# Attended values as one product a head, with the transposed probabilities as weights

## The chip, the cores and the metric

The kernel runs on one core of a Trainium2 chip. The metric is the device time of one execution in microseconds, as the median of several runs. The core's engines are named as in the profile: PE (TensorE, its matmuls), PEld (TensorE, its weight loads), DVE (VectorE), ACT (ScalarE), POOL (GpSimd) and SP (SyncE, here a DMA queue).

## What is computed

Eight batches of 128 tokens with 512 features go through four blocks, each with a residual that is scaled by the tanh of a gate: an autocorrelation attention, a feed-forward net with one hidden unit chosen in each group of 32, a latent cross attention with 16 heads of 32 features, and a feed-forward net by heads on permuted features. The change concerns the third block:

```python
C_q = Q @ Wq_d
C_kv = K @ Wkv_d
CqWqk = (C_q @ W_qk).reshape(b, n, H, LKV)
scores = jnp.einsum('bnhl,bkl->bhnk', CqWqk, C_kv) / jnp.sqrt(LKV)
attn = jax.nn.softmax(scores, axis=-1)
V_up = (C_kv @ Wv_u).reshape(b, nkv, H, HD)          # H = 16, HD = 32
out = jnp.einsum('bhnk,bkhd->bnhd', attn, V_up)
...
x = x + jnp.tanh(g_xattn[1]) * out.reshape(b, n, H * HD)
```

## The kernel before

The kernel is written engine by engine, with semaphores set by hand. It is a software pipeline over the batches: step t works on the first attention of batch t (called a in the code), the first feed-forward net of batch t - 1 (b) and the latent attention of batch t - 2 (c). Steps 0 and 1 fill it and also load and split the large weights; steps 2 to 7 hold all three parts and are called steady here; step 8 is a drain without part a; `last_step` does the latent attention of the last batch between products of the last block (`head_up`, `head_down`), whose inputs are gathered by a permutation from scratch memory and whose results are scattered to the output. The order of the work on each engine is the order in which its program lists the calls (PE: `step` from L894, `last_step` from L981; ACT from L597; DVE from L1229).

One batch of the latent attention goes like this. The scores of four heads at a time (L831, k = 0 to 3) lie in bank 2 or 3 with the tokens of the query on the partitions. DVE takes the negated maxima (L1169), ACT the exponentials and their sums (L560), PE turns each head's 128 x 128 probabilities (`probs_T`, by `turn`, L693), and ACT copies them to `prT` (L567). In `attended` (L838 to L846) each head is then one product with 32 columns of the values `va` as weights and the head's 128 columns of `prT` streamed. Four heads take the four strips of 32 partitions of bank 2, so the result has features on the partitions. ACT copies it to `attT` (L571; `attT` is another name for the tile `x2n`, which is how the profile prints it). `attended_T` (L848) turns it in four transposes into bank 3, with tokens on the partitions, and signals `c_attT`. DVE's `divided` (L1172) takes the reciprocals of the sums, waits for `c_attT` and multiplies bank 3 by them; `third_residual` (L1183) adds the result to `x2`. `result_T` (L852) turns that for the last block.

Around it PE's steady step lists: `probs_T(3)`, `weight_coefficients` (L736), `attended`, `hidden(3)` (the last 256 hidden units, L774), `attended_T`, `mixed` (L741), `ffn_out(2)` (L794), `hidden_T(3)`, `result_T(0)`, `ffn_out(3)`, `result_T(1)`. On DVE the division stands behind `masked_hidden(3)` (L1148), which waits for `hidden(3)`, and ahead of `first_residual` (L1110), which waits for `mixed`. In the last step DVE and not ACT copies the attended values (L1315), and PE runs `turn_over` around the products: matmuls on constants (L881) whose results nobody reads. `third_normalise` (L1222) writes `x2n` for the next batch and waits for `c_attT` of the batch before, since `attT` is the same tile.

The products in question are of 32-bit floats, and the trace shows each of them as two weight loads and two matmuls.

Of the kernel before, what the change touches and what calls it, by code (L numbers as in the profile page):

```python
# [12 lines left out]
ACT = mybir.ActivationFunctionType  # L13
AX = mybir.AxisListType.X

P = 128
NB = 8
D = 512
CT = D // P
# [5 lines left out]
LQ, LKV, NH, HD = 64, 32, 16, 32  # L25
RG = 4
# [72 lines left out]
def build(nc, x, ctx_v, ctx_t, gates, c1r, c2r_in, w1_in, w2_in, wq_in, wqk_in, wkv_in, wv_in, up_in, down_in,  # L99
          perm, fwd_in, inv_in, ident_in, desc_in, out, scratch):  # L100
    es = ExitStack()
    with es:
# [5 lines left out]
        def sig(name, per=1, base=0):  # L108
            return Signal(es.enter_context(nc.semaphore(name)), per, base, s_const)
# [56 lines left out]
        qT = sb("qT", [P, CT, P])  # L166
        ctxT = qT
        va = sb("va", [P, D])
        attT = x2n
        nsmax = sb("nsmax", [P, HG, RG])  # L170
        probs_all = sb("probs_all", [P, 2 + HG, D])
        pr = probs_all[:, 0:2, :].rearrange("p n (r t) -> p n r t", r=RG)
# [82 lines left out]
        c_cqp = sig("c_cqp")  # L255
# [10 lines left out]
        c_exp = sig("c_exp", HG)  # L266
        c_pTp = sig("c_pTp", HG)
        c_pT = sig("c_pT", HG)
        c_pv = sig("c_pv")
        c_pvs = sig("c_pvs")  # L270
        c_attT = sig("c_attT", 1, 1)
        c_rs = sig("c_rs")
        c_att = sig("c_att")
# [201 lines left out]
        def _(act):  # L475
# [90 lines left out]
                act.wait_ge(*c_st.upto(s - 1))  # L566
                act.activation(prT[:, k, :], bank[2 + k % 2][:], ACT.Copy).then_inc(c_pT.sem, 1)  # L567

            def attended(s):
                act.wait_ge(*c_pv.upto(s))  # L570
                act.activation(attT, bank[2][:], ACT.Copy).then_inc(c_pvs.sem, 1)  # L571

            def result(n, s, late):

                at = s * P - PARTS[late][0]
# [21 lines left out]
            def step(t, par, a, b, c):  # L597
                sa, sb_, sc = t, t - 1, t - 2
                fill = t if t < 2 else None
                if b:  # L600
                    ffn_T(sb_)
                if b:
                    gate_high(sb_)
                if c:
                    attention_T(sc)
                if a:
                    context_copies(sa)
                if c:
                    latents(sc)
                if fill == 0:  # L610
                    split(*range(0, 1))
                if fill == 0:
                    split(*range(1, 2))
                if b:
                    hidden_T(0, sb_)
                if fill == 0:
                    split(*range(2, 3))
                if c:
                    queries(sc)
                if a:  # L620
                    correlations(sa)
                if c:
                    values(sc)
                if a:
                    delay_exps(sa)
                if fill == 0:
                    split(*range(3, 5))
                if fill == 0:
                    split(*range(5, 6))
                if fill == 1:  # L630
                    split(*range(9, 10))
                if c:
                    probs(0, sc)
                    probs(1, sc)
                if fill == 1:
                    split(*range(10, 11))
                if c:
                    probs_T(0, sc)
                    probs_T(1, sc)
                if fill == 1:  # L640
                    split(*range(11, 12))
                if b:
                    hidden_T(1, sb_)
                if fill == 1:
                    split(*range(12, 13))
                if c:
                    probs(2, sc)
                    probs(3, sc)
                if a:
                    weights_T(sa)  # L650
                if c:
                    probs_T(2, sc)
                if fill == 0:
                    split(*range(6, 9))
                if c:
                    probs_T(3, sc)
                    attended(sc)
                if fill == 1:
                    split(*range(13, 16))
                if b:  # L660
                    hidden_T(2, sb_)
                if fill == 1:
                    split(*range(16, 17))
                if b:
                    hidden_T(3, sb_)
                if c:
                    result(0, sc, not a)
                if not a:
                    gelu(0, 0, 2)
                if c:  # L670
                    result(1, sc, not a)
                if not a:
                    gelu(0, 2, 4)
# [15 lines left out]
        def _(pe):  # L689
            def turn(dst, src, n, done):  # L690

                for k in range(n):
                    m = pe.transpose(dst[:, k * P:(k + 1) * P], src[:, k * P:(k + 1) * P], ident[:])  # L693
                m.then_inc(done.sem, 1)
# [143 lines left out]
            def attended(s):  # L838

                pe.wait_ge(*c_pT.upto(s))  # L840
                for k in range(HG):
                    for r in range(RG):
                        h = RG * k + r
                        m = pe.matmul(bank[2][HD * r:HD * (r + 1), k * P:(k + 1) * P], va[:, HD * h:HD * (h + 1)],  # L844
                                      prT[:, k, r * P:(r + 1) * P], start=True, stop=True)
                m.then_inc(c_pv.sem, 1)  # L846

            def attended_T(s):  # L848
                pe.wait_ge(*c_pvs.upto(s))
                turn(bank[3], attT, CT, c_attT)  # L850

            def result_T(n, s):  # L852
                if n == 0:
# [24 lines left out]
            def turn_over(n, b):  # L878

                for _ in range(n):  # L880
                    pe.matmul(bank[b][:], desc[:, 0:P], desc[:], start=True, stop=True)  # L881
# [12 lines left out]
            def step(t, par, a, b, c):  # L894
                sa, sb_, sc = t, t - 1, t - 2
                if b:
                    ffn_T(sb_)
                if a:
                    context_coefficients(sa)
                if b:  # L900
                    gate_1(sb_)
                if c:
                    attention_T(sc)
                if b:
                    gate_2(0, sb_)
                if c:
                    latents(sc)
                if b:
                    hidden(0, sb_)
                    gate_2(1, sb_)  # L910
                if a:
                    query_coefficients(sa)
                if c:
                    queries(sc)
                    values(sc)
                if b:
                    hidden_T(0, sb_)
                if a:
                    correlations(sa)
                if b:  # L920
                    hidden(1, sb_)
                if c:
                    scores(0, sc)
                if b:
                    gate_2(2, sb_)
                if c:
                    scores(1, sc)
                if b:
                    ffn_out(0, sb_)
                    hidden(2, sb_)  # L930
                if c:
                    probs_T(0, sc)
                if a:
                    weights_T(sa)
                if c:
                    probs_T(1, sc)
                if b:
                    hidden_T(1, sb_)
                    gate_2(3, sb_)
                if c:  # L940
                    scores(2, sc)
                if c:
                    scores(3, sc)
                if b:
                    ffn_out(1, sb_)
                if c:
                    probs_T(2, sc)
                if b:
                    hidden_T(2, sb_)
                if c:  # L950
                    probs_T(3, sc)
                if a:
                    weight_coefficients(sa)
                if c:
                    attended(sc)
                if b:
                    hidden(3, sb_)
                if c:
                    attended_T(sc)
                if a:  # L960
                    mixed(sa)
                if b:
                    ffn_out(2, sb_)
                if b:
                    hidden_T(3, sb_)
                if c:
                    result_T(0, sc)
                if b:
                    ffn_out(3, sb_)
                if not a:  # L970

                    pe.wait_ge(s_wd.sem, 16 * (CT + 1))
                    head_up(0)
                if c:
                    result_T(1, sc)
                if t == 1:

                    pe.wait_ge(s_wc.sem, 16 * 3)
                    pe.wait_ge(s_lo.sem, NPIECES)

            def last_step(sc):  # L981
# [26 lines left out]
                turn_over(2, 6)  # L1008
                attended(sc)
                turn_over(2, 6)  # L1010
                attended_T(sc)
                turn_over(4, 6)
                result_T(0, sc)
                head_up(3)
                head_down(2)
# [23 lines left out]
        def _(dve):  # L1039
# [180 lines left out]
                normalise(1, x1n, x1[par], b_rstd, b_xn, s)  # L1220

            def third_normalise(s):  # L1222
                dve.wait_ge(*c_attT.upto(s - 1))
                normalise(2, x2n, x2[:], c_rstd, c_xn, s)

            def head_normalise(s):
# [65 lines left out]
            def last_step(sc):  # L1292
# [18 lines left out]
                softmax_shift(3, sc)  # L1311
                probs_T(2)
                probs_T(3)
                dve.wait_ge(*c_pv.upto(sc))
                dve.tensor_copy(attT, bank[2][:]).then_inc(c_pvs.sem, 1)  # L1315
                divided(sc)
                third_residual(sc)

# [64 lines left out]
```

## Time and profile before

| | before |
|---|---|
| median of 3 runs | 451.19 us (450.89 to 451.62) |
| profiled execution | 452.21 us |
| its span | 450.4 us |
| PE matmuls busy | 400.4 us (89%) |
| PE weight loads busy | 279.6 us (62%) |
| DVE busy | 330.3 us (73%) |
| ACT busy | 214.5 us (48%) |
| POOL busy | 81.1 us (18%) |
| mean granted TensorE clock | 0.968 of full |

The span is the time from the first to the last instruction of the profiled execution. The rows further down come from this one execution. Starts are in microseconds from the beginning of the span.

### The profile page before, as it was taken

To read this page: it belongs to the slowest core of one execution; us is meant where nothing else is said; L and a number is where in the kernel's file an instruction comes from. 1 tells how busy PE (TensorE), PEld (TensorE's weight loads), DVE (VectorE), ACT (ScalarE), POOL (GpSimd) and SP (SyncE) were. 2 spreads that over 40 slices of the span, in tenths; PEclk is the share of its full clock that TensorE was granted. 3 is DMA by queue.
4 is the path that set the end of the run, shared out by engine and by line. 5 is a ranking of instruction groups with operands and counts; after the bars stand their busy time and mean duration, and the time that the engine had idled before them with its cause. 6 is when DMAs were issued, how large, how long until landed. Compare 5 with 4: busy or idle time off the path is not lost.

```text
span 450.4 us, 6854 instructions
## 1 busy us (share of the span) xinstructions
PE 400.4 (89%) x2404; PEld 279.6 (62%) x2404; DVE 330.3 (73%) x725; ACT 214.5 (48%) x589; POOL 81.1 (18%) x102
## 2 busy tenths in 40 slices
PE   4175978999999999999999999999999899989872
PEld 1123755677668766876687768766776677754441
DVE  3743998699769986998699869986998595545511
ACT  5542442364436443644364536552755235477432
POOL 1855088200020002000200020002000130000153
PEclk9676998999999999999999999999999999999997
DMA  8552046000110021002100210021000471010241
GB/s 297 167 182 59 36 132 189 2 1 1 70 48 1 1 72 47 1 0 72 47 1 0 71 47 2 1 71 47 1 1 25 140 279 32 30 36 36 83 164 47
DMA packets 19105, 28.62 MB, mean 64 GB/s; under 512 B 1664, under 2 KB 10880, under 8 KB 19072
## 3 DMA queue, kind: packets, MB, share of 16 engines
q1 hardware_dynamic: 9552, 17.50, 12.0%
q0 software_dynamic: 1552, 6.42, 4.1%
q10 hardware_dynamic: 7968, 4.26, 3.4%
q8 instruction: 19, 0.31, 0.3%
q14 instruction: 14, 0.11, 0.1%
HBM read 22.02 MB, written 6.29 MB: 63 GB/s over the span
## 4 chain that ended last, share of the span: by engine, by line
PE 72%; DVE 14%; ACT 5%; issue 4%; POOL 3%; DMA 1%; ACTq 0%; DVEq 0%; POOLq 0%
PE bank L774 16%; PE bank L794 12%; PE bank L693 9%; PE bank L831 6%; PE bank L741 6%; PE bank L736 3%; PE bank L709 3%; PE bank L723 3%; PE bank L874 2%; PE bank L844 2%; POOL rstd L413 2%; PE bank L890 2%; PE bank L755 2%; PE bank L764 2%; PE bank L714 1%
## 5 line engine op out<-in xcount | busy, mean ns | idle before, releaser
L411 POOL TENSOR_TENSOR vare<-mv,eps 128x1 f32<-128x1 f32 x32 | 6.1, 189 | 312.5 <-DVE mv L1053 312.5
L560 ACT ACTIVATE probs_all<-bank,nsmax 128x128 f32<-128x128 f32 x128 | 45.1, 378 | 33.8 <-DVE nsmax L1169 33.8
L523 ACT ACTIVATE hT_hi<-bank 128x512 fp32r<-128x512 f32 (+1 forms) x32 | 17.3, 542 | 75.8 <-PE bank L693 75.8
L794 PE MATMUL bank<-w_hi,hT_hi 128*128 128x512 f32 x112 | 40.9, 481 | 1.3 <-ACT hT_hi L523 0.6
L425 POOL TENSOR_TENSOR w_lo<-probs_all,w_hi 128x1024 fp32r<-128x1024 f32 x14 | 34.3, 2447 | 16.7 <-ACT w_hi L595 16.1
L794 PE MATMUL bank<-w_hi,hT_lo 128*128 128x512 f32 x112 | 32.4, 405 | 3.7 <-DVE hT_lo L1208 2.9
L774 PE MATMUL bank<-w_hi,x1T_hi 128*128 128x512 f32 (+1 forms) x128 | 34.1, 388 | 0.4 <-DVE x1T_lo L1201 0.3
L831 PE MATMUL bank<-ckv,qT 128*128 128x512 f32 x64 | 31.5, 594 | 0.7 <-ACT qT L550 0.7
L794 PE MATMUL bank<-w_lo,hT_hi 128*128 128x512 f32 x112 | 31.3, 395 | 0.0
L774 PE MATMUL bank<-w_hi,x1T_lo 128*128 128x512 f32 (+1 forms) x128 | 31.3, 366 | 0.0
L774 PE MATMUL bank<-w_lo,x1T_hi 128*128 128x512 f32 (+1 forms) x128 | 31.2, 366 | 0.0
L693 PE MATMUL bank<-ident,probs_all 128*128 128x128 f32 x192 | 28.9, 274 | 1.5 <-DVE probs_all L1185 0.8
L794 PEld LDWEIGHTS bank<-w_hi,hT_hi 128*128 128x128 f32 x112 | 20.4, 189 | 15.8 <-issue 10.8
L741 PE MATMUL bank<-work,inv 128*128 128x512 f32 x64 | 28.9, 594 | 0.1
L1169 DVE TENSOR_REDUCE nsmax<-bank 128x4 f32<-128x512 f32 x32 | 21.5, 687 | 9.2 <-PE bank L831 9.1
L560 ACT ACTIVATION_READ_ACCUMULATOR probs_all<-bank,nsmax 128x1 f32 x128 | 27.8, 217 | 0.0
L794 PEld LDWEIGHTS bank<-w_hi,hT_lo 128*128 128x128 f32 x112 | 20.4, 188 | 11.9 <-DVE hT_lo L1208 7.6
L1102 DVE TENSOR_TENSOR work<-bank,work 128x512 f32<-128x512 f32 x32 | 19.9, 682 | 10.6 <-PE bank L736 10.6
L693 PEld LDWEIGHTS bank<-ident,probs_all 128*128 128x128 f32 x192 | 22.8, 140 | 7.0 <-ACT probs_all L560 1.4
L693 PE MATMUL bank<-ident,ffn 128*128 128x128 f32 x144 | 23.3, 281 | 3.7 <-DVE ffn L1057 3.5
L774 PEld LDWEIGHTS bank<-w_hi,x1T_hi 128*128 128x128 f32 x128 | 21.1, 188 | 7.3 <-issue 3.6
L774 PEld LDWEIGHTS bank<-w_hi,x1T_lo 128*128 128x128 f32 x128 | 22.3, 188 | 4.4
(150 smaller groups left out, 871.1 us busy)
## 6 DMA issues: line engine op xcount, KB each, us to landing
probs_all<-in_w SPq DMA_DIRECT2D x14, 512.0 KB, 4.0
scratch<-probs_all ACTq DMA_DIRECT2D x14, 256.0 KB, 2.3
ctx_in<-in_ctx SPq DMA_DIRECT2D x8, 256.0 KB, 3.3
x_and_x<-in_x SPq DMA_DIRECT2D x8, 256.0 KB, 3.5
qT<-in_ctx_t SPq DMA_DIRECT2D x8, 256.0 KB, 2.6
probs_all<-in_c2r SPq DMA_DIRECT2D x2, 448.0 KB, 7.1
scratch<-probs_all SPq DMA_DIRECT2D x2, 256.0 KB, 2.8
inv<-in_inv SPq DMA_DIRECT2D x1, 384.0 KB, 5.5
```

The costliest lines, as they stand in the source:

```text
L425: i = pool.tensor_tensor(lo, raw, hi.bitcast(F32), ALU.subtract)
L523: act.activation(hT_hi[:, 0:n], bank[4][:, 0:n], ACT.Copy).then_inc(b_hT.sem, 1)
L560: e = act.activation(pr[:, k % 2, r, :], bank[2 + k % 2][:, r * P:(r + 1) * P], ACT.Exp, bias=nsmax[:, k, r:r + 1], accum_out=sums[:, k, r ...
L693: m = pe.transpose(dst[:, k * P:(k + 1) * P], src[:, k * P:(k + 1) * P], ident[:])
L709: pe.matmul(bank[j][:], fwd[:, j, :], ctx_in[:], start=True, stop=True).then_inc(a_kv.sem, 1)
L723: m = pe.matmul(bank[1][:, n * P:(n + 1) * P], xo[:, j, n * P:(n + 1) * P], inv[:, j, :], start=j == 0, stop=j == 1)
L741: m = pe.matmul(bank[1][:], inv[:, 2 + j, :], xo[:, j, :], start=j == 0, stop=j == 3)
L774: m = pe.matmul(bank[6][:, 0:n], x[:, k, :], w[:, k, k0:k0 + n], start=j == 0, stop=j == len(passes) - 1)
L794: m = pe.matmul(bank[7][:], x[:, k * P:(k + 1) * P], w[:, k0 // P + k, :], start=q == 0 and j == 0, stop=q == nq - 1 and j == len(passes) - 1)
L831: pe.matmul(bank[2 + k % 2][:], qT[:, k, :], ckv[:].rearrange("p r t -> p (r t)"), start=True, stop=True)\
L1102: m = dve.tensor_tensor(xo[:, 2 * j + k, :], bank[1 - j][:], kf[:, 2 * j + k, :], ALU.mult)
L1169: dve.tensor_reduce(nsmax[:, k, :], bank[2 + k % 2][:].rearrange("p (r t) -> p r t", t=P), AX, ALU.max, negate=True).then_inc(c_max.sem, 1)
```

## The change

`attended` is written the other way round. The weights are now the 128 columns of a head's transposed probabilities, and the 32 columns of its values are streamed; the result has tokens on the partitions and goes straight to the head's 32 columns of bank 3, where the division reads it. The last of the 16 products signals `c_attT`. `attended_T`, the copy to `attT` on ACT (in the last step on DVE), the name `attT` and the two semaphores between them go, and with `attended_T` the four `turn_over` matmuls behind it in the last step. `third_normalise` now waits for the latent products (`c_cqp`) of the batch before, which read the tile `x2n` last.

```diff
-        attT = x2n
...
-        c_pv = sig("c_pv")
-        c_pvs = sig("c_pvs")
...
-            def attended(s):
-                act.wait_ge(*c_pv.upto(s))
-                act.activation(attT, bank[2][:], ACT.Copy).then_inc(c_pvs.sem, 1)
...
                     probs_T(3, sc)
-                    attended(sc)
...
                 pe.wait_ge(*c_pT.upto(s))
                 for k in range(HG):
                     for r in range(RG):
-                        h = RG * k + r
-                        m = pe.matmul(bank[2][HD * r:HD * (r + 1), k * P:(k + 1) * P], va[:, HD * h:HD * (h + 1)],
-                                      prT[:, k, r * P:(r + 1) * P], start=True, stop=True)
-                m.then_inc(c_pv.sem, 1)
-
-            def attended_T(s):
-                pe.wait_ge(*c_pvs.upto(s))
-                turn(bank[3], attT, CT, c_attT)
+                        cols = slice(HD * (RG * k + r), HD * (RG * k + r + 1))
+                        m = pe.matmul(bank[3][:, cols], prT[:, k, r * P:(r + 1) * P], va[:, cols], start=True, stop=True)
+                m.then_inc(c_attT.sem, 1)
...
                     hidden(3, sb_)
-                if c:
-                    attended_T(sc)
...
                 attended(sc)
                 turn_over(2, 6)
-                attended_T(sc)
-                turn_over(4, 6)
                 result_T(0, sc)
...
             def third_normalise(s):
-                dve.wait_ge(*c_attT.upto(s - 1))
+                dve.wait_ge(*c_cqp.upto(s - 1))
                 normalise(2, x2n, x2[:], c_rstd, c_xn, s)
...
                 probs_T(3)
-                dve.wait_ge(*c_pv.upto(sc))
-                dve.tensor_copy(attT, bank[2][:]).then_inc(c_pvs.sem, 1)
                 divided(sc)
```

## Rows read from the trace of the kernel before

**Rows 1.** The page: span, busy times by engine, the chain by engine.

```profile
span 450.4 us, 6854 instructions
PE 400.4 (89%) x2404; PEld 279.6 (62%) x2404; DVE 330.3 (73%) x725; ACT 214.5 (48%) x589; POOL 81.1 (18%) x102
...
PE 72%; DVE 14%; ACT 5%; issue 4%; POOL 3%; DMA 1%; ACTq 0%; DVEq 0%; POOLq 0%
```

**Rows 2.** Busy time by stretch: length, engines, granted clock, DMA share, GB/s.

```profile
117.50:162.80 45.30, 44.63 (x264) 32.73 (x263) 38.06 (x87) 22.62 (x68) 3.16 (x8) 1.00 0.10 30
...
299.00:344.30 45.30, 44.64 (x264) 32.70 (x263) 38.08 (x87) 22.63 (x68) 3.16 (x8) 1.00 0.06 18
```

**Rows 3.** Chain in order of time, one steady step: start, us, what.

```profile
208.34 1.01 PE bank L844 x32
209.35 1.58 PE bank L774 x12
210.93 0.44 PE bank L693 x4
211.37 3.45 PE bank L741 x8
...
214.84 0.76 DVE x_and_x L1110
```

**Rows 4.** Timeline there: start, us, instruction, count, idle before and releaser.

```profile
209.28 0.53 PEld L774 LDWEIGHTS bank<-w_hi,x1T_hi 128*128 128x128 f32 x4 [0.20 <-issue]
...
211.76 0.69 DVE L1180 TENSOR_TENSOR probs_all<-bank,rs 128x512 f32<-128x512 f32 x1
...
214.84 0.75 DVE L1110 SCALAR_TENSOR_TENSOR x_and_x<-bank,tgate,x_and_x 128x512 f32<-128x512 f32 x1 [0.66 <-PE bank L741]
```

**Rows 5.** Groups by line and shape: count, busy us, mean ns, idle before.

```profile
L820 PEld LDWEIGHTS bank<-cq,wqk 128*128 128x128 f32 x64 | 8.3, 191 | 3.3 <-ACT cq L537 1.8 <-issue 1.4
L844 PEld LDWEIGHTS bank<-probs_all,va 128*32 128x32 f32 x256 | 6.5, 109 | 6.3 <-issue 4.5 <-ACT probs_all L567 0.9 <-DVE probs_all L1303 0.8
...
L844 PE MATMUL bank<-probs_all,va 128*32 128x128 f32 x256 | 8.6, 276 | 1.0 <-ACT probs_all L567 0.7 <-DVE probs_all L1303 0.4
```

**Rows 6.** Chain in order of time, products with weights of 128 columns.

```profile
185.07 0.89 PE bank L820 x8
...
186.63 1.92 PE bank L723 x16
```

**Rows 7.** Timeline of the last step's scores: weight loads and matmuls.

```profile
404.29 0.30 PEld L831 LDWEIGHTS bank<-ckv,qT 128*128 128x128 f32 x2 [1.22 <-ACT qT L550]
404.29 1.98 PE L831 MATMUL bank<-ckv,qT 128*128 128x512 f32 x4 [0.73 <-ACT qT L550]
...
404.83 0.19 PEld L831 LDWEIGHTS bank<-ckv,qT 128*128 128x128 f32 x1 [0.24 <-issue]
```

**Rows 8.** Chain in order of time, the drain.

```profile
385.44 1.08 PE bank L844 x32
...
388.55 2.81 PE bank L794 x12
```

**Rows 9.** Chain in order of time, the last step.

```profile
415.82 1.12 PE bank L844 x32
...
416.97 0.70 DVE x2n L1315
...
417.72 0.67 PE bank L693 x4
...
418.48 0.70 DVE probs_all L1180
```

**Rows 10.** A gap in the filling: timeline of PE, then busy time by stretch.

```profile
69.22 1.30 PE L794 MATMUL bank<-w_hi,hT_lo 128*128 128x512 f32 x4 [2.07 <-DVE hT_lo L1208]
...
70.20:70.80 0.60, 0.60 (x4) 0.48 (x3) 0.57 (x2) 0.00 (x0) 0.60 (x1) 0.50 0.92 376
73.20:73.80 0.60, 0.60 (x3) 0.15 (x2) 0.60 (x2) 0.38 (x1) 0.52 (x2) 0.68 0.88 314
```

## The prediction

> **What bounds the kernel now.** I read the page first. TensorE's matmuls are busy for 400.4 us of a span of 450.4 us, and TensorE has 72% of the chain that ended last [rows 1]. An average over stages proves nothing about one stage, so the second view is the busy time from one start of the attended products to the next. In the steady steps PE is busy 44.63 of 45.30 us, at full clock, and VectorE 38 [rows 2]. There are five such stretches between 117.5 and 344.3 us, all within 0.03 us of the same share. PE has no room in them: what is added to its queue is added to the step.
>
> The third view is the chain in order of time around the place that changes [rows 3]. Attended products 1.01 us, third part of the hidden units (`hidden(3)`) 1.58 us, four transposes (`attended_T`) 0.44 us, then the mixing products. Not one wait for another engine stands between 208.34 and 214.82 us. The copy of the attended values on ScalarE lies beside `hidden(3)` and holds nobody up. So this is a question of PE's own price per product, and only in the last step a question of a chain through VectorE.
>
> **The change, part by part.**
>
> *What goes from PE in a steady step.* The old products, 1.01 us, and the transposes, 0.44 us [rows 3]. Also a gap of 0.20 us between the last old product and the first load of `hidden(3)` [rows 4]; I put it down to PE's going from strips of 32 columns back to the whole array, and let it go, because the new product uses the whole array. From the end of the product before (208.34) to the start of the mixing (211.37) are 3.03 us. Of these 1.58 - 0.20 = 1.38 us of `hidden(3)` stay, and 1.65 us go.
>
> *What comes.* Sixteen products per batch as before, but the weights are now 128 columns of transposed probabilities, and 32 columns of values are streamed. The old line has 256 loads and 256 matmuls for 16 x 8 = 128 products [rows 5]: a product in this type is two pairs of load and matmul. The new block is thus 32 pairs a batch too, and its price is 32 p, where p is the time from one pair to the next.
>
> *The price p.* Streaming is cheap. The query projection (L820, 128-column weights, 128 columns streamed) takes 0.89 us for 8 pairs, 0.111 us each [rows 6]; a quarter of the columns would be some 0.028 us. The load isn't. A 128-column load is recorded with 191 ns and a 32-column one with 109 ns [rows 5]: 82 ns for 96 columns, 0.85 ns a column, so 109 ns for 128 columns, and the remaining 80 ns or so are a latency that pairs can share. The best row is in the scores of the last step: two loads of 0.19 us each lie within 0.30 us, so the second starts 0.11 us after the first, and a third only when PE's next 512-column matmul has begun [rows 7]. I read this as: a load can start as soon as the matmul before it has taken its weights, and takes 0.11 us until its own matmul can start. With 0.028 us of stream beside it the load decides, p = 0.11 us, and the block takes 3.52 us in place of 1.01.
>
> Bounds for p. From below 0.105, which is 0.82 ns a column if the 109 ns of the short load are rounded against me; if loads didn't bind at all, 0.028 (a rival, below). From above 0.12, from the correlation products (1.92 us for 16 pairs with 128-column weights, [rows 6]). I take 0.11 because the pair of loads shows it with nothing else in the way.
>
> Here a rule of the Trainium skill speaks against the edit: "TensorEngine Tiling (Array Packing)", section "When to Use Tiling", advises, where 32 columns would be streamed, to swap stationary and streamed operand and to work in four column tiles, which is the form of before. Its factor of up to four would make the block, as an estimate, 4 x 1.01 = 4.04 us, and the sum below +18.3 us.
>
> *Steady steps.* The cost of a step is 32 p - 1.65 = 3.52 - 1.65 = +1.87 us. This holds for the six steps t = 2 to 7. Nobody else takes it up: `mixed` comes 0.44 us sooner after `hidden(3)`, and VectorE, which had waited 0.66 us for it, still comes first by some 0.2 us [rows 4]; both move with PE.
>
> *Edits that cost nothing.* ScalarE loses a 0.60 us copy in each of seven steps; it isn't on the chain, and its next copy, hT_hi(2), only comes sooner. The division no longer waits for transposes, but it didn't wait before: it started at 211.76, directly behind the masked hidden units and the reciprocals in VectorE's own order, and those hang on `hidden(3)` [rows 4]. The wait in `third_normalise` moves from the transposes to the latent products of the same earlier batch; both are over half a step earlier, so nothing queues behind it.
>
> *The drain, t = 8.* PE had waited for ScalarE's copy here, so the first load shows too. From 385.44 to the next output products at 388.55 are 3.11 us [rows 8]; after it 33 p + 1.38. That is 33 p - 1.73 = +1.90 us.
>
> *The last step.* Here the block stands in a chain through three engines: products 1.12 us, VectorE's copy 0.70, transposes 0.67, division [rows 9]. From the start of the products (415.82) to the division (418.48) are 2.66 us. The copy, the transposes and four filler products go; the new chain is 32 p and a tail of some 0.2 us (the 276 ns of an old matmul less 0.11 us of stream, and 0.02 us to VectorE, [rows 5, 6, 9]). That is 32 p - 2.45 = +1.07 us. Everything after it (the third residual, the head products, the gathers, the last scatters) hangs on the division, and moves with it.
>
> *Sum.* 6 x (32 p - 1.65) + (33 p - 1.73) + (32 p - 2.45), about 256 p - 14.0. With p = 0.11 this is 28.2 - 14.0 = +14.2 us; with 0.105, +12.9; with 0.12, +16.7. The profiled execution took 452.21 us (its span 450.4 and 1.8 around it), 1.02 us above the median of the runs, 451.19. So 466.4 us like the profile, and 465.4 us like the median.
>
> **The rivals.**
>
> *The clock.* During the new block the array streams only 0.028 of every 0.11 us. PE's clock falls to its lower level (1.2 GHz) when PE has had little to do: in the filling steps it had stood 2.07 us idle before 69.22, and the granted clock was 0.50 from about 70.2 to 73.6 us [rows 10]. At half clock 3.4 us do the work of 1.7, so each fall costs some 1.7 us of a full queue. For it speaks that the block is longer than that idle time and that its stream is thin. Against it: loads fill the gaps of the stream, and in all steady steps the clock stayed at 1.00 [rows 2]; no row shows a stretch bound by loads. Three to eight of the blocks could fall, 5 to 14 us; with five it would be +14.2 + 8.5, about 474 us. Chance 0.24.
>
> *Load and stream in a row.* If a load couldn't run beside the matmul ahead of it, p would be 0.11 + 0.028 = 0.138 us: +21.3 us, 472.5 us. Against it stands the load at 404.83, which ends well inside the run of matmuls that goes on to 406.27 [rows 7]. Chance 0.07. The Trainium skill bears on this: "TensorE: Matmul & The Clock Gate", part 3, section "The mechanism", says that a load overlaps a matmul in flight only where their row groups differ; here they are the same (128 rows), and the trace disagrees with it for long streams.
>
> *The other side: loads that don't bind.* One mechanism: if loads of 128 columns could follow one another faster than any row shows, the stream would decide. The point from which it decides is 256 p = 14.0, p = 0.055 us, half of the spacing in [rows 7]. With p = 0.028 the sum is -6.9 us, 444.3 us. For it speaks only that 0.109 to 0.12 in the rows of whole-array products are also what 128 columns of stream take, so these alone don't prove that the load binds. Against it stand the two loads 0.11 us apart, with no finished stream between them. Chance 0.05; a p near the break-even, and so no change, 0.02.
>
> **How the numbers follow.** Forecast 0.62, clock 0.24, in a row 0.07, loads that don't bind 0.05, between them 0.02. The likeliest gives 465.4 us; its own bounds, 464.1 to 467.9, come from p. The range takes in these with 1 us below for what the sums leave out, the loads in a row, and the clock rival up to five falls: 463.0 to 474.0 us. A difference of 0.2% is about what a measurement of this kernel can tell from none. Faster 0.04, same 0.02, slower 0.94.
>
> **What would show it.** The new line should hold 256 loads of some 0.19 us, first starts 0.11 us apart, and blocks of about 3.5 us; the steady step should go from about 45.4 to about 47.2 us, with no new wait of PE ahead of the mixing, and `hidden(3)` should follow without the 0.20 us. A granted clock below 1.00 behind the blocks would show the clock rival, a spacing near 0.03 the other side, one near 0.14 the loads in a row. In the last step the division should start about 3.7 us after the products do. The prediction would be wrong in kind if PE's step got longer by much less than the block, since then PE wasn't what sets the step.

## The result, and the profile after

| | before | after |
|---|---|---|
| median | 451.04 us (450.48 to 451.62, 4 runs) | 472.98 us (471.64 to 475.56, 4 runs) |
| profiled execution | 452.21 us | 475.56 us |
| its span | 450.4 us | 473.8 us |
| mean granted TensorE clock | 0.968 | 0.948 |

The ratio is 1.0497, with a 95% interval of 1.0464 to 1.053: 21.9 us slower. The forecast was 465.4 us, 14.2 us slower, in a range of 463.0 to 474.0. The profiled execution of the kernel after is the slowest of its four, and the clock of the other three was higher on average (0.957 to 0.960).

The page after answers to [rows 1]. PE is busier than before (400.4 us there), its share of the chain is one point higher, and the line of the granted clock, in 40 equal slices of the span, dips below 9 again and again after the filling.

```profile
span 473.8 us, 6774 instructions
...
PE 424.2 (90%) x2368; PEld 306.5 (65%) x2368; DVE 329.3 (70%) x724; ACT 210.1 (44%) x582; POOL 81.7 (17%) x102
...
PEclk9677999999899999998999999999998999799898
...
PE 73%; DVE 12%; issue 4%; ACT 4%; POOL 3%; ACTq 0%; DVEq 0%; POOLq 0%
```

In the kernel after, L836 is the line of the attended products, L766 that of the hidden units and L733 that of the mixing products. The products first, all 256 pairs of load and matmul together (minimum, median and maximum in ns, first and last start in us):

```profile
L836 PEld LDWEIGHTS bank<-va,probs_all x256: 186/192/338, 116.5 to 440.0; 128*128 128x128 f32 x128
L836 PE MATMUL bank<-va,probs_all x256: 192/276/402, 117.0 to 440.0; 128*128 128x32 f32 x128
```

Then the chain in order of time around two blocks, which answers to [rows 3]:

```profile
213.35 3.65 PE bank L836 x32
217.01 2.72 PE bank L766 x12
219.73 3.62 PE bank L733 x8
...
262.24 3.49 PE bank L836 x32
265.73 1.50 PE bank L766 x12
267.23 3.45 PE bank L733 x8
```

The second block is what was forecast: 3.49 us for 32 pairs, 0.109 us each, `hidden(3)` behind it without its gap, no transposes, and the mixing at once. In the first, the same 12 matmuls of `hidden(3)` take 2.72 us. The reason is in the granted clock, the third number from the right, in the stretches behind that block, and in the drain:

```profile
212.80:216.20 3.40, 3.40 (x30) 3.16 (x28) 2.81 (x5) 0.00 (x0) 0.00 (x0) 1.00 0.00 0
216.60:219.80 3.20, 3.20 (x16) 3.20 (x16) 0.00 (x0) 0.00 (x0) 0.00 (x0) 0.50 0.02 5
220.20:223.60 3.40, 3.40 (x10) 1.68 (x9) 2.75 (x7) 0.00 (x0) 0.00 (x0) 1.00 0.00 0
...
404.60:407.80 3.20, 3.20 (x17) 3.20 (x16) 0.00 (x0) 0.00 (x0) 0.00 (x0) 0.50 0.00 0
408.00:411.00 3.00, 3.00 (x10) 2.33 (x8) 2.59 (x5) 0.00 (x0) 0.00 (x0) 0.50 0.00 0
```

PE was at its lower level, 1.2 GHz, behind five of the eight blocks (the steps t = 2, 4 and 7, the drain, where it lasted twice as long, and the last step). The busy time from one block's start to the next gives the price. Such stretches took 45.3 us before [rows 2]:

```profile
117.14:166.07 48.93, 48.26 (x263) 36.25 (x261) 38.17 (x87) 22.00 (x67) 3.17 (x8) 0.97 0.09 28
...
213.35:262.24 48.89, 48.23 (x263) 36.66 (x261) 38.16 (x87) 22.00 (x67) 3.17 (x8) 0.97 0.09 28
262.24:309.51 47.27, 46.60 (x262) 35.16 (x261) 38.16 (x87) 21.96 (x67) 3.17 (x8) 1.00 0.10 29
```

A step at full clock takes 47.27 us, the 47.2 that was named; a step with a fall 1.6 us more. So the products had the price that was worked out, and the rival of the clock came on top of it. That reading had to be tested: the clock could also have followed a new wait that made PE idle. The trace already speaks against that. PE is idle for 0.67 us in a stretch with a fall (48.93 - 48.26) and for the same 0.67 us in one without (47.27 - 46.60), and between 117 and 350 us the waits of PE on other engines add up to 2.7 us, against 2.4 us before.

### The profile page after: what moved, and what is told of

Same layout as the page of the kernel before. It is cut to its first block, busy times and chain, and to the rows that moved or that the text cites. A ratio compares the mean times of both kernels' runs of the same rounds, so it can differ in the third digit from the quotient of the medians.

```text
span 473.8 us, 6774 instructions
## 1 busy us (share of the span) xinstructions
PE 424.2 (90%) x2368; PEld 306.5 (65%) x2368; DVE 329.3 (70%) x724; ACT 210.1 (44%) x582; POOL 81.7 (17%) x102
## 4 chain that ended last, share of the span: by engine, by line
PE 73%; DVE 12%; issue 4%; ACT 4%; POOL 3%; ACTq 0%; DVEq 0%; POOLq 0%
PE bank L766 16%; PE bank L786 12%; PE bank L685 8%; PE bank L836 6%; PE bank L823 6%; PE bank L733 6%; PE bank L728 3%; PE bank L701 3%; PE bank L715 2%; PE bank L861 2%; POOL rstd L410 2%; PE bank L877 2%; PE bank L747 2%; PE bank L756 1%; PE bank L802 1%
## 5 line engine op out<-in xcount | busy, mean ns | idle before, releaser
L1131 DVE SCALAR_TENSOR_TENSOR ffn<-bank,eq 128x512 f32<-128x512 f32 (+1 forms) x32 | 19.8, 619 | 26.9 <-issue 20.5
L766 PE MATMUL bank<-w_hi,x1T_hi 128*128 128x512 f32 (+1 forms) x128 | 35.5, 402 | 0.4 <-DVE x1T_lo L1184 0.3
L836 PEld LDWEIGHTS bank<-va,probs_all 128*128 128x128 f32 x256 | 30.5, 196 | 4.6 <-issue 2.9
L766 PE MATMUL bank<-w_hi,x1T_lo 128*128 128x512 f32 (+1 forms) x128 | 33.0, 384 | 0.0
L766 PE MATMUL bank<-w_lo,x1T_hi 128*128 128x512 f32 (+1 forms) x128 | 33.0, 384 | 0.0
L786 PE MATMUL bank<-w_lo,hT_hi 128*128 128x512 f32 x112 | 31.9, 402 | 0.0
L836 PE MATMUL bank<-va,probs_all 128*128 128x32 f32 x256 | 30.3, 279 | 1.0 <-ACT probs_all L564 0.7
L786 PEld LDWEIGHTS bank<-w_hi,hT_hi 128*128 128x128 f32 x112 | 20.9, 194 | 15.7 <-issue 10.8
L733 PE MATMUL bank<-work,inv 128*128 128x512 f32 x64 | 30.1, 614 | 0.1
```

The costliest lines, as they stand in the source:

```text
L733: m = pe.matmul(bank[1][:], inv[:, 2 + j, :], xo[:, j, :], start=j == 0, stop=j == 3)
L766: m = pe.matmul(bank[6][:, 0:n], x[:, k, :], w[:, k, k0:k0 + n], start=j == 0, stop=j == len(passes) - 1)
L786: m = pe.matmul(bank[7][:], x[:, k * P:(k + 1) * P], w[:, k0 // P + k, :], start=q == 0 and j == 0, stop=q == nq - 1 and j == len(passes) - 1)
L836: m = pe.matmul(bank[3][:, cols], prT[:, k, r * P:(r + 1) * P], va[:, cols], start=True, stop=True)
L1131: dve.scalar_tensor_tensor(out=h[:, 0:n], in0=bank[6][:, 0:n], scalar=0.0, in1=eq[:, 0:n], op0=ALU.max, op1=ALU.mult).then_inc(b_h.sem, 1)
```

## The experiments

Each experiment is set against the median of runs of the kernel before that were timed with it.

**A fuller stream at the same number of loads.** If the load sets the 0.109 us of a pair, there is room beside it for a stream of 128 columns. Each head's product may stream the columns of the heads to its right too, since those are overwritten by the later heads.

```diff
-                        cols = slice(HD * (RG * k + r), HD * (RG * k + r + 1))
+                        h = RG * k + r
+                        cols = slice(HD * h, min(HD * h + 128, D))
```

> Each product streams up to 128 columns of values in place of 32 (its own 32 and those to the right, which the later heads overwrite), so the result is the same and PE streams four times as much. Theory: a pair of load and matmul costs 0.109 us because of the load, and the rest of the loss (about 8 us of 22) is the clock, which falls behind blocks whose stream is thin. Then four times the stream is free: pairs stay at 0.109 to 0.113 us, the granted clock stays at 1.00 in all steps, and the time falls from about 473 to 464 to 466 us. Rival, stream and load in a row: pairs at about 0.19 us, 485 us or more. Rival, the rest is a new wait and not the clock: no change, about 473 us.

465.72 us (465.24 to 466.96) against 450.81: ratio 1.0318 (1.0276 to 1.0361), +14.9 us. The 256 pairs stream up to four times as many columns, and the block is as long as before at full clock (chain of one step, the products here in L837, the other lines as in the kernel after):

```profile
257.98 3.49 PE bank L837 x32
261.47 1.50 PE bank L766 x12
262.97 3.45 PE bank L733 x8
```

In the profiled execution the stretches from block to block, the drain and the last step among them, show the clock at full speed behind every block; the 0.95 of the last stretch comes from the end of the execution, when PE has nothing left to do:

```profile
116.20:163.45 47.25, 46.59 (x262) 35.09 (x261) 38.16 (x87) 21.98 (x67) 3.18 (x8) 1.00 0.10 29
...
210.69:257.98 47.29, 46.64 (x261) 35.11 (x261) 38.16 (x87) 22.03 (x67) 3.17 (x8) 1.00 0.09 29
...
395.40:428.22 32.82, 29.63 (x230) 19.24 (x233) 15.93 (x30) 18.48 (x56) 2.54 (x5) 1.00 0.09 29
428.22:464.00 35.78, 22.85 (x234) 14.26 (x236) 9.49 (x20) 12.40 (x24) 11.46 (x13) 0.95 0.29 93
```

Stream and load don't add (the rival that gave 0.19 us a pair falls), and more streaming makes the kernel about 7 us faster. A new wait would have stayed; it didn't, so that rival falls too. What is left, 14.9 us, is what the pairs cost beyond the old products, copy and transposes. The traces give the same without the filling: from the first block's start to the end are 347.8 us (464.0 - 116.20), against 332.9 before (450.4 - 117.50).

**The thin block cut in four.** The 32-column products stay, with dense products of the same step between the four groups of heads (in the drain, which has fewer products, between two pairs of groups). The last step keeps its block in one piece. The conditions around the calls, and the new arguments of the helpers, are left out here.

```diff
-                    weight_coefficients(sa)
-                    attended(sc)
+                    weight_coefficients(0, sa)
+                    attended(0, sc)
+                    weight_coefficients(1, sa)
+                    attended(1, sc)
                     hidden(3, sb_)
-                    mixed(sa)
+                    attended(2, sc)
+                    mixed((0,), sa)
+                    attended(3, sc)
+                    mixed((1, 2, 3), sa)
```

> The 32-column products stay, but the block is cut into its four groups of heads with dense products of the same step between them (half of the weight coefficients, hidden(3), the first mixing product). Theory of the clock: with the thin stretches at 0.9 us each the clock stays up in most steps; 465 to 467 us (up to 0.5 us a step may come from the later division). Rival, the rest of the loss is a new wait: 473 us or more.

468.05 us (466.13 to 470.12) against 450.81: ratio 1.0351 (1.0305 to 1.0396), +17.2 us, somewhat above the 465 to 467 us that were expected. The only trace, of the slowest of its four executions, shows one reason: no step up to the drain had a fall, but the last step, whose block wasn't cut, had a long one (stretches by time; the first of them is as long as a step but isn't one):

```profile
257.00:304.00 47.00, 46.34 (x258) 34.66 (x257) 37.96 (x85) 21.64 (x68) 3.17 (x8) 1.00 0.09 27
430.60:434.00 3.40, 3.21 (x27) 2.71 (x26) 0.52 (x1) 0.90 (x2) 0.00 (x0) 1.00 0.00 0
434.80:441.20 6.40, 5.85 (x39) 3.32 (x41) 3.13 (x7) 2.14 (x4) 0.74 (x2) 0.50 0.16 44
```

A steady step takes 47.4 us here (47.34 to 47.39 from first group to first group), 0.1 more than with the fuller stream; the last step takes 38.7 us (468.3 - 429.62) in place of 35.8. Two different edits, one of the streamed columns and one of the order, hold the clock in the steps, and both make the stream of PE in such a place less thin. That carries the theory further than the first alone.

**One part alone.** The new products in the last step only, all other steps as before; and the other way round. In the first the edit is this, with the copy on VectorE left out as in the change:

```diff
-                attended(sc)
+                attended_direct(sc)
                 turn_over(2, 6)
-                attended_T(sc)
-                turn_over(4, 6)
                 result_T(0, sc)
```

> The new products in the last step alone, the old strips, copy and transposes in all others. By the sum: +1.07 us at full clock, about 452.2 us; if the clock falls behind this one block, some 1.7 us more, 453.8 us. Rival, the shorter chain wins here (copy, transposes and fillers gone count more than the products): faster than before by 0.5 us or more.

> The new products in steps 2 to 8, the old strips, copy and transposes in the last step. Theory: seven times 1.8 to 1.9 us from the loads, 13 us, and four to six falls of the clock of 1.65 us each: 470 to 474 us, nearly all of the loss. Rival, much of the loss sits in the last step: under 468 us.

Last step alone: 454.55 us (452.62 to 454.64) against 450.81, ratio 1.0064 (1.0039 to 1.0089), +3.7 us. One of the seven, 452.62, is near the 452.2 us named for full clock; the others, 453.4 to 454.6 us, are near or above the 453.8 named for a fall. In the profiled execution (453.36 us) the clock fell behind this block; the kernel before had no fall in this place, so it goes with the block:

```profile
416.00:419.40 3.40, 2.48 (x21) 1.99 (x20) 1.21 (x2) 0.18 (x1) 0.00 (x0) 1.00 0.00 0
419.80:423.00 3.20, 3.20 (x24) 2.03 (x28) 1.98 (x4) 0.10 (x1) 0.74 (x2) 0.50 0.15 44
```

The last step takes 37.3 us there (451.6 - 414.29), 2.7 more than before: the 1.07 of the sum and one fall. The five executions from 453.96 us up had a lower mean clock (0.968 against 0.972), so part of the +3.7 us lies in a place that no trace shows.

All but the last: 471.74 us (469.49 to 473.35) against 450.81, ratio 1.0454 (1.0395 to 1.0513), +20.9 us. The two parts give 24.7 us together, the whole change gave 21.9. They needn't add up: which blocks a fall strikes differs from execution to execution (three in the profile of this kernel, five in that of the change).

**The last step alone, with the fuller stream.** As above, with up to 128 columns streamed.

> The new products in the last step alone, as in the run of that kind, but with up to 128 columns streamed. Theory: the run with 32 columns took 452.6 to 454.6 us because the clock fell behind the block in some executions; with the fuller stream 1.07 to 1.2 us above before, about 452.0 us, in every execution. Rival, the extra is a wait of the last step: 453 to 454.6 us as there.

452.0 us (450.71 to 454.37) against 450.89: ratio 1.0031 (1.001 to 1.0052), +1.1 us, about the +1.07 that the sum had for the last step. In the profiled execution (451.48 us), which had no fall behind the block, that step takes 35.8 us (449.7 - 413.94) against 34.6 before. That this would hold in every execution, as was expected, did not come true: five of ten took 452.5 us or more. Their mean granted clock was 0.974 or 0.962, against 0.977 or 0.978 in the other five, so the clock was lower somewhere in them; without their traces it stays open where. The kernel before scatters in the same way: of its 26 executions beside this run those at a mean clock of 0.975 took 449.4 to 450.5 us, those at 0.971 450.6 to 451.8. A difference of 1 us between two medians is therefore no more than one such fall can make, wherever it lies.

**Half of the loads.** Only every second head is multiplied, with the fuller stream, so half of the attended values are not computed.

```diff
-                    for r in range(RG):
+                    for r in range(0, RG, 2):
```

> The new products with up to 128 columns streamed, but only for every second head; the columns of the others hold what the product of the head to the left leaves there, so that half of the attended values aren't computed. 128 pairs in all in place of 256. Theory: the price is the number of loads times 0.109 us, 128 x 0.109 = 14.0 us, against the 14.0 us that the old products, copy and transposes cost on the path: no change, 450.5 to 452 us. Rival, part of the loss is a fixed cost of the block and not of its loads: above 453 us.

452.3 us (452.07 to 453.3) against 450.89: ratio 1.0029 (1.0018 to 1.004), +1.4 us. One block of 16 pairs in the chain:

```profile
251.50 1.73 PE bank L837 x16
253.24 1.47 PE bank L766 x12
254.71 3.45 PE bank L733 x8
```

128 pairs fewer are worth 14.9 - 1.4 = 13.5 us, 0.105 us each: nearly all of the loss is proportional to the pairs. The steady steps say it without the scatter of the medians. From block to block they take 45.47 us here ((342.47 - 115.12) / 5) and 47.26 with all heads ((352.52 - 116.20) / 5), which makes 0.112 us a pair. The median is a little above the range that was expected; the sum had put this point at 0.0. Of the 1.4 us that remain, part is not the block's. In the profiled execution (452.07 us) the clock also fell at about 438.8 us, near the end of the last step, while PE still had work: eight matmuls of `head_up` that take 1.09 us with all heads (at 454.19) take 1.90 here (at 438.83). Whether the other executions had this too is not known.

**Where the new layout might be a gain.** In the last step the copy and the transposes lie in a chain through three engines, and PE runs fillers. Here the products can start a group at a time, as soon as the group's probabilities are there, in place of fillers. They stream up to 128 columns and write to bank 6, where the division now reads; these lines, and VectorE's copy that goes, are left out here. All other steps as before.

```diff
                 probs_T(0, sc)
-                turn_over(3, 6)
+                head_up(2, (0,))
                 probs_T(1, sc)
                 scores(2, sc)
-                turn_over(1, 6)
+                head_up(2, (1,))
                 scores(3, sc)
-                head_up(2)
+                attended_direct(0, sc)
                 probs_T(2, sc)
-                turn_over(4, 6)
+                attended_direct(1, sc)
                 probs_T(3, sc)
-                turn_over(2, 6)
-                attended(sc)
-                turn_over(2, 6)
-                attended_T(sc)
-                turn_over(4, 6)
+                attended_direct(2, sc)
+                attended_direct(3, sc)
+                pe.wait_ge(*m_y.upto(1))
+                turn_over(3, 7)
                 result_T(0, sc)
```

> All steps but the last as before. In the last step the new products stand in place of the filler matmuls, a group of heads as soon as its probabilities are turned and copied (results in bank 6, up to 128 columns streamed so that the clock stays up, the two halves of head_up(2) drawn ahead of them), and only the last group's 8 pairs stay between the last copy and the division. Theory: where the chain through engines and not PE's queue sets the end, the missing copy and transposes are a gain: 8 x 0.109 + 0.2 = 1.07 us from the copy to the division in place of 2.66, so 1.6 us less, about 449.3 us and faster than before. Rival: PE becomes late in the last step itself and gives it back: no change or slower.

450.91 us (448.61 to 451.22) against 450.89: ratio 0.999 (0.9974 to 1.0005), no change that can be told. The chain shows why. The products behind the last transposes are short, but the halves of `head_up(2)` take 1.06 us each, and hold up the second turn of probabilities and the last scores (L832 are the scores, L885 `head_up`, L694 the transposes, L859 the new products, L1190 the division):

```profile
403.12 1.99 PE bank L832 x4
...
407.28 1.06 PE bank L885 x8
408.34 0.59 PE bank L694 x4
408.93 0.86 PE bank L832 x2
409.79 1.06 PE bank L885 x8
410.85 1.07 PE bank L832 x2
...
414.23 0.66 PE bank L694 x4
414.89 1.87 PE bank L859 x16
...
416.85 0.70 DVE probs_all L1190
```

From the first scores to the division are 13.73 us; before they were 418.48 - 404.29 = 14.19 [rows 7, 9]. Of 1.6 us expected, 0.46 came: the rival, PE late in the last step itself. So `head_up(2)` went back to its place, with only one group of products between the turns and three behind the last (again against the kernel before):

```diff
                 head_up(2)
                 probs_T(2, sc)
-                turn_over(4, 6)
+                attended_direct(0, sc)
                 probs_T(3, sc)
-                turn_over(2, 6)
-                attended(sc)
-                turn_over(2, 6)
-                attended_T(sc)
-                turn_over(4, 6)
+                attended_direct(1, sc)
+                attended_direct(2, sc)
+                attended_direct(3, sc)
+                pe.wait_ge(*m_y.upto(1))
+                turn_over(3, 7)
                 result_T(0, sc)
```

> As the run with early products, but head_up(2) and the fillers ahead of it stand where they stood before, so that the chain of scores and exponentials isn't held up (there the turn of the last probabilities came 1.0 us later after the first scores than before). Now one group of products lies between the two turns of probabilities, and three (24 pairs, 2.6 us) behind the last turn. Theory: the division comes 2.6 + 0.2 us after the end of the last turn in place of 3.7 us, so 0.9 us less than before, about 450.0 us. Rival, the last step absorbs it in a later wait: no change.

450.58 us (448.66 to 453.0) against 451.38: ratio 0.9987 (0.9966 to 1.0008). In the chain the gain is there, 13.44 us from the first scores to the division, 0.75 less than before (lines as above; the division is L1191):

```profile
401.55 1.98 PE bank L832 x4
...
410.24 0.65 PE bank L694 x4
410.89 0.89 PE bank L859 x8
411.78 0.50 PE bank L694 x4
412.29 2.61 PE bank L859 x24
...
414.99 0.70 DVE probs_all L1191
```

From the division to the end it takes 446.9 - 414.99 = 31.9 us, as before (450.4 - 418.48), so the profiled execution keeps the gain of 0.75 us. That it took 448.66 us, 3.55 less than the profiled execution before, is mostly from elsewhere: its first scores already start 2.74 us earlier (401.55 against 404.29). The timing is of the same sign and size, but its interval takes in no change: that this kernel beats the one before isn't shown.

## Why the prediction was right, and where it was not

**What bounds the kernel: right.** PE had no room in the steady steps, and what was added to its queue came out at the end: 47.27 us a step at full clock against the 47.2 named.

**The price of a pair: right.** p was put at 0.11 us from the spacing of two loads [rows 7]; the block shows 3.49 / 32 = 0.109 us. That the stream doesn't set it is shown by the run that streams up to four times as much at the same price; that the loss goes with the number of pairs is shown by the run with half of them, which gives back 13.5 us. That within a pair it is the load of 128 columns, and not a fixed cost of any pair, is the reading of the recorded loads (191 ns against 109 ns for 32 columns, [rows 5]); no run changed the width of the load alone. The rivals "loads that don't bind" and "load and stream in a row" have both fallen: the pairs stay at 0.109 us, where 0.028 and 0.138 had been named. The Trainium skill ("TensorE: Matmul & The Clock Gate", part 3, "The mechanism") says that a load overlaps a matmul in flight only where their row groups differ. This case's trace disagrees: 128-column loads in the same row groups ran beside streams of up to 128 columns at an unchanged 0.109 us. The Trainium skill ("TensorEngine Tiling (Array Packing)", "When to Use Tiling") advises to swap the operands and to work in four column tiles where 32 columns would be streamed. This case's trace agrees with that advice: the new block is 3.49 / 1.01 = 3.5 times as long.

**The sum at full clock: right, 0.7 us short.** +14.2 forecast, +14.9 measured with the fuller stream. The steady step was worked out at +1.87 and measured at +1.9. Within it two sizes were a little off against each other: the block takes 3.49 us and not 3.52, and `hidden(3)` behind it 1.50 and not 1.38, so that of the gap's 0.20 us only 0.08 came off the chain. The drain had +1.90 and took 32.82 us in place of 30.4 [rows 8, 9], 2.4 more. About 0.2 us of the 0.54 that were missing lie in the block itself: from its start to the next output products are 5.24 us (395.40 to 400.64), where 33 p + 1.38 = 5.01 had been named. The rest is a wait that wasn't costed. In that step no mixing products follow, and so VectorE's order (masked hidden units, division, statistics, the normalisation, and only then hT_lo of the last chunk) is late for PE by 0.34 us; before, PE's matmuls did not stand idle there. In the run with the fuller stream:

```profile
404.68 0.63 PE L786 MATMUL bank<-w_lo,hT_hi 128*128 128x512 f32 x2
...
405.65 0.73 PE L786 MATMUL bank<-w_hi,hT_lo 128*128 128x512 f32 x2 [0.34 <-DVE hT_lo L1192]
```

The last step was put at +1.07: its stretch took 35.78 us against 34.6 (450.4 - 415.82), +1.2, and alone with the fuller stream the kernel was 1.1 us slower. The division started 3.87 us after the products (432.09 - 428.22), where about 3.7 was named: the block takes 3.77 us here, as in the drain, and not the 3.52 of the sum.

**The clock: the step that failed.** The forecast read "in all steady steps the clock stayed at 1.00" and "loads fill the gaps of the stream" as evidence that the clock would hold, and gave its fall a chance of 0.24. It fell behind five of eight blocks. The price was right: 1.6 us a fall in a full step against the 1.7 worked out. With five falls the rival gave 474.9 us like the profile (452.21 + 14.2 + 8.5), and the profiled execution, with five, one of them twice as long, took 475.56. That the median, 472.98 us, lies near the rival's 474 is in part luck: how many blocks would fall was a guess from three to eight, and how many fell in the executions without a trace isn't known. Nor do the runs show which of the like blocks are struck: those of t = 3, 5 and 6 load and stream the same and had no fall. The forecast's own bounds, 464.1 to 467.9 us, lie 5 us below the median; it is inside the stated range only because the range had been opened to this rival. What was wrong is the weight of the evidence: the rows at full clock were all of stretches whose stream was full, so they said nothing on a block that loads all the time and streams a quarter of it. The stream of 0.028 us in 0.11 was in the text, and the gap in [rows 10] showed that the clock can be lost in a place not much shorter. The rival, and not the forecast, is what happened.

**What cost nothing: right.** The division still started right behind the reciprocal, VectorE still came before the mixing, by 0.34 us (it had 0.66 in [rows 4], and 0.2 was named), and no new wait of ScalarE or of `third_normalise` appears:

```profile
267.66 0.24 DVE L1159 RECIPROCAL rs<-sums 128x16 f32<-128x16 f32 x1
...
267.94 0.69 DVE L1163 TENSOR_TENSOR probs_all<-bank,rs 128x512 f32<-128x512 f32 x1
...
270.70 0.75 DVE L1093 SCALAR_TENSOR_TENSOR x_and_x<-bank,tgate,x_and_x 128x512 f32<-128x512 f32 x1 [0.34 <-PE bank L733]
```

## What to carry to other kernels

Which operand is the weights decides what a small product costs: where 32 columns meet 128, make the 32 the weights, and price the other way by its pairs of load and matmul, here 0.109 us for each load of 128 columns of this type, with 32 as with up to 128 columns streamed. Transposes and copies that vanish pay only where they lie on the chain; in a stage that PE's queue bounds, count PE's own time alone. And ask of a block of loads not only how long it is but what it streams: here a thin block brought the clock down behind it at 1.6 us a fall, and widening the stream with columns that are overwritten later bought that back at no cost.

## What was not expected of the hardware

PE's weight loads were busy 3.16 of 3.40 us in the block at 212.80, back to back, and the granted clock fell behind it all the same, to 0.50 from about 216.6 to 219.8 us; with up to 128 columns streamed beside the same loads it stayed at 1.00 in the profiled execution. Loads alone didn't hold the clock here. And a stream four times as long was not merely cheap but free: 3.49 us for the 32 pairs in both kernels. That seems to be the limit, as an estimate: the mixing products stream 512 columns in 3.45 / 8 = 0.43 us, which makes 0.108 us for 128, as long as the load; no run streamed more.
